# Transposing the two normalised f16 arrays of each token group by DMA instead of on the matrix engine

**Profiler page.** How to read it: one execution, slowest core, us unless ns; L and a number is a source line. 1 busy time by engine, 2 the same in 40 slices (tenths; PEclk the granted TensorE clock), 3 DMA queues, 4 the chain that set the end, 5 groups by cost and what they waited for, 6 DMA issues and landing times.

```text
span 1699.3 us, 46101 instructions
## 1 busy us (share of the span) xinstructions
PE 1416.2 (83%) x14831; PEld 1206.2 (71%) x14832; DVE 1058.6 (62%) x2840; ACT 846.2 (50%) x1480; POOL 704.2 (41%) x993
## 2 busy tenths in 40 slices
PE   4882478788888888888752599999999999999996
PEld 3782256566666666666641398988889898988996
DVE  3563468888888888888858544444444444444443
ACT  1211356766666666666641255444544454445443
POOL 1000245565666666666543333333333333333331
PEclk9896688999999999999965599999999999999998
DMA  9983123221111111111220011111111111111110
GB/s 224 306 214 109 38 57 101 83 92 46 49 57 56 57 51 57 51 57 51 76 89 14 19 37 42 36 42 39 40 37 42 38 39 38 41 40 41 38 41 12
DMA packets 76564, 110.39 MB, mean 65 GB/s; under 512 B 8785, under 2 KB 62494, under 8 KB 76375
## 3 DMA queue, kind: packets, MB, share of 16 engines
q1 hardware_dynamic: 61256, 72.92, 14.7%
q0 software_dynamic: 12304, 34.28, 6.8%
q10 hardware_dynamic: 2944, 2.42, 0.6%
HBM read 80.56 MB, written 36.16 MB: 69 GB/s over the span
## 4 chain that ended last, share of the span: by engine, by line
PE 60%; DVE 12%; ACT 8%; issue 8%; POOL 1%; DMA 0%; DVEq 0%; ACTq 0%; POOLq 0%
PE ps L1563 20%; PE ps L1422 7%; PE ps L1583 7%; PE ps L1584 6%; PE ps L1585 6%; PE ps L1444 5%; PE ps L1586 2%; DVE arena L486 2%; DVE arena L1090 2%; PE ps L1572 2%; PE ps L1426 2%; DVE arena L1075 1%; DVE arena L1074 1%; ACT arena L804 1%; PE ps L1503 1%
## 5 line engine op out<-in xcount | busy, mean ns | idle before, releaser
L904 ACT ACTIVATE arena<-ps,inv_h 128x768 f32<-128x768 f32 x194 | 172.8, 891 | 372.4 <-PE ps L1563 372.4
L1563 PE MATMUL ps<-arena,w_all 128*128 128x128 f16 (+1 forms) x5820 | 349.3, 220 | 3.2 <-ACT arena L904 2.7
L1563 PEld LDWEIGHTS ps<-arena,w_all 128*128 128x128 f16 (+3 forms) x5820 | 332.2, 98 | 13.1 <-issue 2.8
L1583 PE MATMUL ps<-w_all,arena 128*128 128x192 f16 (+1 forms) x1164 | 287.8, 247 | 2.9 <-DVE arena L1346 2.9
L1585 PE MATMUL ps<-w_all,arena 128*128 128x192 f16 (+1 forms) x1164 | 286.9, 247 | 0.0
L1584 PE MATMUL ps<-w_all,arena 128*128 128x192 f16 (+1 forms) x1164 | 286.9, 247 | 0.0
L729 POOL DMA_INDIRECT out_dram<-arena x97 | 102.5, 1056 | 401.3 <-DVE arena L1341 386.3
L1339 DVE SCALAR_TENSOR_TENSOR arena<-ps,arena 128x192 f32<-128x192 f32 x97 | 40.5, 418 | 276.7 <-PE ps L1586 276.7
L1346 DVE SCALAR_TENSOR_TENSOR arena<-arena,g_scale 128x768 f16<-128x768 f32 x194 | 191.6, 1029 | 2.0 <-ACT arena L907 2.0
L907 ACT ACTIVATE arena<-arena,g_scale 128x768 f16<-128x768 f32 x194 | 181.4, 935 | 7.9
L1444 PEld LDWEIGHTS ps<-arena 128*128 128x128 f32 x1080 | 131.9, 195 | 47.3 <-DVE arena L486 27.8
(11 more groups left out here) (263 smaller groups left out, 2990.9 us busy)
## 6 DMA issues: line engine op xcount, KB each, us to landing
ffn_rows<-arena SPq DMA_DIRECT2D x30, 577.5 KB, 3.3
arena<-h_rows SPq DMA_DIRECT2D x60, 288.0 KB, 3.2
arena<-in_L_ffn_W_dram SPq DMA_DIRECT2D x18, 576.0 KB, 6.2
w_all<-in_x_dram SPq DMA_DIRECT2D x16, 588.0 KB
arena<-in_L_ffn_W_dram SPq DMA_DIRECT2D x18, 384.0 KB, 3.6
arena<-in_L_ffn_W_dram SPq DMA_DIRECT2D x36, 192.0 KB, 4.6
h_rows<-in_txt_dram POOLq DMA_DIRECT2D x1, 6144.0 KB, 31.6
h_rows<-w_all SPq DMA_DIRECT2D x16, 147.0 KB
```

The lines of the kernel that those rows point to most:

```text
L904: act.activation(g32[i].rearrange("p (b f) -> p b f", b=2), ps[:, bank:bank + 2, 0:384], ACT.Gelu, scale=inv_h[:, 0:1]).then_inc(gelu_done ...
L1563: last = nc.tensor.matmul(o, lhs, r, start=m == 0, stop=m == 4)
L1583: nc.tensor.matmul(o, hi, wc(W2hi), start=c == 0, stop=False)
```

**Starting point.**

- time, median of 3 runs: 1701.81 us (1694.21 to 1702.83)
- span of the profiled execution: 1699.3 us
- PE busy in the whole span: 1416.2 us (83%)
- DVE, ACT, POOL busy in the whole span: 1058.6, 846.2, 704.2 us
- PE, DVE, ACT, POOL busy between 500 and 600 us: 86.3, 86.4, 70.1, 64.8 us of 100
- busy share of the 16 DMA engines between 500 and 600 us: 0.18
- PE busy between 1000 and 1650 us (expert stage): 639.6 us of 650

**Computes.**

```python
h = tok_ref(x, W, b)                      # (16, 196, 192)
h = concatenate([h, txt], axis=1)         # (16, 708, 192)
h = h + attn_ref(layernorm(h), W_in, ...)     # layernorm(h) @ W_in: 192 x 902, scan, gate, norm, @ W_out
h = h + ffn_ref(layernorm(h), Ws, bs, W1, b1, W2, b2)   # router: layernorm(h) @ Ws, 192 x 9; best expert
```

**Modification.** The TensorE transposes of `xn_h` and `rows_h` into PSUM and the two ScalarE copies that brought them back are gone. In their place, the sync engine issues three transposing DMAs per array and group, each 128 x 384 f16 from on-chip memory to on-chip memory. One ScalarE copy per array and group stays (`copy_hi`). The sync engine's step has the transposes behind the load of `h` and ahead of the store of finished rows and the load of the residual.

```diff
+            def turn(dst, src, done):
+                for k in range(GT):
+                    sp.dma_start_transpose(dst[:, k], src[:, k, 0:PK]).then_inc(done, 16)
+
+            def turn_x(group):
+                at_least(sp, xhi_done, group.n + 1)
+                at_least(sp, xlo_done, group.n + 1)
+                at_least(sp, proj_mm, 4 * group.n)
+                turn(xT, xn_h, x_turned[group.par])
+
+            def turn_n(group):
+                at_least(sp, nhi_done, group.n + 1)
+                at_least(sp, nlo_done, group.n + 1)
+                at_least(sp, lg_mm, group.n)
+                turn(nT, rows_h[group.par], n_turned[group.par])
...
             def step(group):                                   # sync engine
                 if valid(group.shift(2)):
                     load_h(group.shift(2))
+                if valid(group.shift(1)):
+                    turn_x(group.shift(1))
+                if valid(group.shift(-2)):
+                    turn_n(group.shift(-2))
                 if valid(group.shift(-3)):
                     store_rows(group.shift(-3))
                 if valid(group.shift(-1)):
                     load_res(group.shift(-1))
...
-                def move_split(AC, DD, E, sem_):               # ScalarE
-                    act.activation(AC, ps[:, 0, 0:384].bitcast(f16)..., ACT.Copy).then_inc(sem_, 1)
-                    src = ps[:, 1, 0:192].bitcast(f16).rearrange("p (k t) -> p k t", k=GT)
-                    act.activation(DD, src, ACT.Copy).then_inc(sem_, 1)
-                    act.activation(E[0:DK1], src[0:DK1], ACT.Copy).then_inc(sem_, 1)
+                def copy_hi(T, E, sem_):
+                    act.activation(E[0:DK1], T[0:DK1, :, 1], ACT.Copy).then_inc(sem_, 1)
 
                 tanh(0)
                 if valid(p3):
-                    at_least(act, t3_mm, p3.n + 1)
+                    act.wait_ge(n_turned[p3.par], 16 * GT * (p3.j + 1))
                     at_least(act, lg_mm, p3.n)
-                    move_split(nAC, nD, nE, t3_ev)
+                    copy_hi(nT, nE, t3_ev)
...
                 tanh(3)
                 if valid(nxt):
-                    at_least(act, t1_mm, nxt.n + 1)
+                    act.wait_ge(x_turned[nxt.par], 16 * GT * (nxt.j + 1))
                     at_least(act, proj_mm, 4 * nxt.n)
-                    move_split(xAC, xDD, xE, t1_ev)
+                    copy_hi(xT, xE, t1_ev)
...
-                    split_T(xn_h, t1_mm)                       # TensorE, behind y_tile(2)
...
-                    split_T(rows_h[pp.par], t3_mm)             # TensorE, end of the step
```

More of the change, by code:

```diff
@@ L218, in build_kernel @@
         ar = Area(STAGE)
+        xT = ar.take(GT * 3 * P // 2).bitcast(f16).rearrange("p (k a t) -> p k a t", k=GT, a=3)
+        nT = ar.take(GT * 3 * P // 2).bitcast(f16).rearrange("p (k a t) -> p k a t", k=GT, a=3)
         k3 = lambda ap, w: ap.rearrange("p (k w) -> p k w", w=w)
@@ L226, in build_kernel @@
         xn_h = k3(ar.take(GT * D).bitcast(f16), PK)
-        xAC = ar.take(GT * P).bitcast(f16).rearrange("p (a k t) -> p a k t", a=2, k=GT)
-        xDD = ar.take(GT * P // 2).bitcast(f16).rearrange("p (k t) -> p k t", k=GT)
         xE = ar.take(GT * P // 2).bitcast(f16).rearrange("p (k t) -> p k t", k=GT)
@@ L233, in build_kernel @@
         n32 = k3(ar.take(GT * D), D)
-        nAC = ar.take(GT * P).bitcast(f16).rearrange("p (a k t) -> p a k t", a=2, k=GT)
-        nD = ar.take(GT * P // 2).bitcast(f16).rearrange("p (k t) -> p k t", k=GT)
         nE = ar.take(GT * P // 2).bitcast(f16).rearrange("p (k t) -> p k t", k=GT)
@@ L321, in build_kernel @@
         ld_experts = sem("ld_experts")
-        settled_v, settled_g = sem("settled_v"), sem("settled_g")
+        settled_v, settled_g, settled_s = sem("settled_v"), sem("settled_g"), sem("settled_s")
         prep_v = sem("prep_v")
@@ L342, in build_kernel @@
         xlo_done = sem("xlo_done")
-        t1_mm = sem("t1_mm")
+        x_turned = sems("x_turned", 2)
         t1_ev = sem("t1_ev")
@@ L372, in build_kernel @@
         nlo_done = sem("nlo_done")
-        t3_mm = sem("t3_mm")
+        n_turned = sems("n_turned", 2)
         t3_ev = sem("t3_ev")
@@ L554, in store_rows @@
                 sp.dma_start(ffn_rows[bass.ds(row0, GT * P), :].rearrange("(k p) d -> p k d", p=P), rows[group.par]).then_inc(st_rows[group.par], 16)
+            def turn(dst, src, done):
[3 more added lines that the diff above has]
+                at_least(sp, xhi_done, group.n + 1)
+                settle(sp, settled_s)
+                at_least(sp, xlo_done, group.n + 1)
+                settle(sp, settled_s)
+                at_least(sp, proj_mm, 4 * group.n)
+                settle(sp, settled_s)
+                turn(xT, xn_h, x_turned[group.par])
+            def turn_n(group):
+                at_least(sp, nhi_done, group.n + 1)
+                settle(sp, settled_s)
+                at_least(sp, nlo_done, group.n + 1)
+                settle(sp, settled_s)
+                at_least(sp, lg_mm, group.n)
+                settle(sp, settled_s)
+                turn(nT, rows_h[group.par], n_turned[group.par])
             def step(group):
@@ L824, in move_y @@
                     act.activation(yT[:, k, :], ps[:, T2_BANK[k], 0:384], ACT.Copy).then_inc(t2_ev, 1)
-                def move_split(AC, DD, E, sem_):
-                    act.activation(AC, ps[:, 0, 0:384].bitcast(f16).rearrange("p (a k t) -> p a k t", a=2, k=GT), ACT.Copy).then_inc(sem_, 1)
-                    src = ps[:, 1, 0:192].bitcast(f16).rearrange("p (k t) -> p k t", k=GT)
-                    act.activation(DD, src, ACT.Copy).then_inc(sem_, 1)
-                    act.activation(E[0:DK1], src[0:DK1], ACT.Copy).then_inc(sem_, 1)
+                def copy_hi(T, E, sem_):
+                    act.activation(E[0:DK1], T[0:DK1, :, 1], ACT.Copy).then_inc(sem_, 1)
                 tanh(0)
                 if valid(p3):
-                    at_least(act, t3_mm, p3.n + 1)
+                    act.wait_ge(n_turned[p3.par], 16 * GT * (p3.j + 1))
                     at_least(act, lg_mm, p3.n)
-                    move_split(nAC, nD, nE, t3_ev)
+                    copy_hi(nT, nE, t3_ev)
                 if valid(prv):
@@ L845, in step @@
                     at_least(act, ln1_p, 4 * (nxt.n + 1))
-                    at_least(act, t1_mm, nxt.n)
                     at_least(act, xlo_done, nxt.n)
+                    if valid(group):
+                        act.wait_ge(x_turned[group.par], 16 * GT * (group.j + 1))
                     for k in range(GT):
@@ L1398, in step @@
                 par = group.par
[L1400 to L1407, removed]
                 def proj(group, q):
@@ L1413, in proj @@
                     if q == 0:
-                        at_least(pe, t1_ev, 3 * (group.n + 1))
+                        at_least(pe, t1_ev, group.n + 1)
+                        pe.wait_ge(x_turned[group.par], 16 * GT * (group.j + 1))
                         at_least(pe, t2_ev, 3 * (group.n - 1) - 1)
@@ L1418, in proj @@
                     at_least(pe, silu_done, 4 * group.n + q - 1)
-                    for m, (T, W, n) in enumerate(((xAC[:, 0], WiA, P), (xAC[:, 0], WiB, P), (xAC[:, 1], WiA, P), (xDD, WiD, P), (xE, WiE, E_ROWS))):
+                    for m, (T, W, n) in enumerate(((xT[:, :, 0], WiA, P), (xT[:, :, 0], WiB, P), (xT[:, :, 2], WiA, P), (xT[:, :, 1], WiD, P), (xE, WiE, E_ROWS))):
                         if q < 3:
@@ L1425, in proj @@
                                 c0 = PROJ + i * D_STATE
-                                last = nc.tensor.matmul(ps[0:D_STATE, b + i, 0:384], W[0:n, c0:c0 + D_STATE], T[0:n].rearrange("p k t -> p (k t)"),
+                                last = nc.tensor.matmul(ps[0:D_STATE, b + i, 0:384].rearrange("p (k t) -> p k t", k=GT), W[0:n, c0:c0 + D_STATE], T[0:n],
                                                         start=m == 0, stop=m == 4)
@@ L1453, in step @@
                 proj(group, 1)
-                if valid(pp) or valid(p3):
-                    at_least(pe, t1_ev, 3 * (min(group.n, GROUPS - 1) + 1 if isinstance(group.n, int) else group.n + 1))
                 if valid(p3):
-                    at_least(pe, t3_ev, 3 * (p3.n + 1))
+                    at_least(pe, t3_ev, p3.n + 1)
+                    pe.wait_ge(n_turned[p3.par], 16 * GT * (p3.j + 1))
+                    at_least(pe, h2_done, 3 * (p3.n + 1))
+                    at_least(pe, lg_read, p3.n)
                     for k in range(GT):
                         o = ps[:, 0, 384 + k * EXPERTS:384 + (k + 1) * EXPERTS]
-                        for m, (T, W) in enumerate(((nAC[:, 0, k], WsA[:, :]), (nAC[:, 0, k], WsB[:, :]), (nAC[:, 1, k], WsA[:, :]),
-                                                    (nD[:, k], WsD[:, :]), (nE[0:E_ROWS, k], WsE[0:E_ROWS, :]))):
+                        for m, (T, W) in enumerate(((nT[:, k, 0], WsA[:, :]), (nT[:, k, 0], WsB[:, :]), (nT[:, k, 2], WsA[:, :]),
```

(6 more changed lines are left out.)

**Estimate beforehand.** Latency inside the group loop was taken to bound the kernel: +2.3 and +3.6 us less about 0.9 absorbed, +5.0 us a group times 30 groups, +150 us, giving 1850 us, between 1745 and 2010 us; chance of slower 0.88.

**Effect.** Slower: a run takes 9.2% more time than it did.

| | before | after |
|---|---|---|
| median of 4 runs each | 1700.19 us | 1856.44 us (1850.32 to 1859.89) |
| ratio | | 1.0918, 95% interval 1.0885 to 1.0951 |
| profiled execution: span | 1699.3 us | 1856.8 us |
| PE, DVE, ACT, POOL busy, 500 to 600 us | 86.3, 86.4, 70.1, 64.8 | 74.4, 66.1, 45.1, 48.7 |
| mean PEclk, 500 to 600 us | 0.98 | 0.85 |

The change costs 156 us, nearly all of it in the group stage; the expert stage is the same. In the profiled executions the group stage runs from 171 us (the first of the first projections) to 882 us (end of the last output projection) before, and from 175 to 1036 us after; what follows takes 817 and 820 us. No engine is busier there than before: all four are idler, which is how a latency in a loop looks.

The account below looks back on a forecast made before the run.

Parts of the forecast that it names:

- no engine bounds the group stage: Group stage: no engine is full, one group takes 20.86 us, and latency inside the loop across TensorE, ScalarE and VectorE sets the time.
- the 18 short transposes and four copies taken away: Group stage: work taken off TensorE and ScalarE was claimed not to be what counts.
- The time from the first of three DMAs to the use of their data: Three transposing DMAs per array: taken as 5.5 us, with no profile row showing a transposing DMA.
- floor of 4.0: Three issues in sequence, then a plain load's 3.2 us: about 4 us; the two places then give about +87 us, 1789 us.
- ceiling of 9.6: Three full plain-load latencies one after another, 9.6 us; the kernel would then take over 2050 us.
- The place where x is transposed: Last projection to the next group's first: shared xT, DMAs and copies put it at 615.3 instead of 613.02, +2.3 us.
- The place where rows_h is transposed: Before the decay's Exp on ScalarE: waiting for the DMAs moves it to 622.3 instead of 618.75, +3.6 us.
- absorbed by slack and saved work: Both places lie in one loop: about 0.9 us was taken off their sum, leaving +5.0 us a group.
- +5.0 us a group times 30 groups: Group stage: the two places less the absorbed part, over 30 groups, give +150 us.
- the store and the residual's load behind the transposes in the sync queue: Sync queue: both now stand behind the transposes, called a smaller threat, with no size given.
- data there after 2.5 us both waits would be hidden: Rival at both places: the three DMAs overlap, the loop loses about 1 us of copies a group, about 1672 us; faster 0.07.

**Why the prediction was right, and which step of it failed.**

1. That no engine bounds the group stage and that latency inside its loop sets the time: right. After the change all four engines are idler, and the period rose from 21.3 to 27.3 us.

2. That the 18 short transposes and four copies taken away would be worth little: right as to the full change. Nothing of them shows in its turn of the loop, where every stretch is as long as before or longer. They are hidden there, not worth nothing: with the same DMAs issued and no engine waiting for their data, the first projection came 3.6 us after the third scan burst in the mean, against 4.6 in the kernel before.

3. The time from the first of three DMAs to the use of their data was put at 5.5 us, between a floor of 4.0 (three plain issues, then a plain load's 3.2 us) and a ceiling of 9.6. Measured: 5.0 us. The parts were different from the floor's: each transposing DMA held the sync queue for 1.2 us, not 0.4, and the data was there 2.4 us after the start of the last issue, not 3.2. With plain DMAs of the same blocks in their place it took 3.3 us, and the kernel 1770.9 instead of 1856.4 us.
   The Trainium skill, Advanced Engine Details and Errata, section X-Bar Transpose (TRN2), says that transposing DMAs are as fast as regular ones on this chip. For three blocks of 96 KB the runs here show otherwise: 5.0 against 3.3 us, most of the difference (1.4 us) on the issuing queue.

4. The place where x is transposed, between the last projection of a group and the first of the next: +2.3 us predicted, +1.9 measured (4.62 to 6.56 us; +2.0 in the mean). The step is right; y_tile(2) begins by its row at 608.40 us, not 608.45, which changes nothing.

5. The place where rows_h is transposed, ahead of the decay's Exp on ScalarE: +3.6 us predicted, +3.1 measured from the first projection to the output projection (6.52 to 9.60 us; +2.7 in the mean). Both places came out under their terms, as the 5.5 us was 0.5 too long.

6. "I let about 0.9 us be absorbed by slack and saved work": wrong in sign, and the step of the prediction that failed. Nothing was absorbed; behind the output projection 1.4 us came on top in the turn shown, 1.2 us a group in the mean. Two causes lie there side by side. After 2.2 us of idle time of TensorE its granted clock fell from 1.0 to 0.5, and the output projection took 4.85 instead of 3.17 us. And the product that forms the scan matrix took VectorE 2.58 instead of 0.96 us in every second group, where GpSimd's product of the same kind had started 0.05 us ahead of it. Either alone lengthens the stretch from the output projection to the first scan burst, 3.6 to 3.8 us before: with only the slow projection it is 4.7 us in the groups after, with only the slow product 4.9 to 5.2, with both 4.9, with neither 3.4.
   The Trainium skill, SBUF — State Buffer, section SBUF: two separate sides, says that a VectorE instruction with two inputs in SBUF, beside a GpSimd instruction that reads SBUF, needs a port pair that the two engines share as an exclusive lock, held by whoever starts first for the whole instruction. The trace agrees: GpSimd's product takes 1.82 us, and VectorE's, started 0.05 us behind it, 2.58, which is the rest of that and its own 0.96; where VectorE is 0.04 us ahead it takes 0.96, and GpSimd's 2.61. Of the 300 pairs in the ten kernels measured, VectorE's took 0.96 us in all 219 where it started first and about 2.58 in all 81 where GpSimd's did.

7. +5.0 us a group times 30 groups: the sum of 150 us stands near the measured 156 because two errors cancel, which was luck. A group in the steady part costs 6.0 us more, and 156 / 6.0 is only about 26 groups' worth; at both ends of the stage the pipeline fills and drains, and not every group pays the full price.

8. That the store and the residual's load behind the transposes in the sync queue are a smaller threat: right for this kernel. With the store put ahead of rows_h's transposes it took 1853.2 us. They are a limit just beneath: with the waits for the transposed data taken away the kernel took 1758.5 us, and 1741.0 with the store first as well.

9. That with data there after 2.5 us both waits would be hidden: by the prediction's own sum the second would not quite be, 616.35 + 2.5 + 0.48 = 619.3 against 618.75 us. It did not come to that, as the three issues alone took 3.8 us.

The main cause of the 156 us is the round trip of 5.0 us from issuing three transposing DMAs to using their data, at two places of a loop in which each group's next step waits for it. Two runs carry this. With the same DMAs issued, but no engine waiting for what they bring, 98 us came back (1758.5 us). With plain DMAs, whose round trip is 1.7 us shorter, 86 us came back (1770.9 us), where 1.7 x 2 x 26 is 88.

The two places do not add up. With x alone transposed by DMA the kernel took 111 us more than before, with rows_h alone 97, with both 156. With x alone, dummy matmuls in TensorE's gap brought 1807.7 down to 1756.6 us; of the 2.7 us a group that came back, 1.0 was the first projection at full clock, and 1.7 lay behind the output projection, where VectorE's product was fast again in every group (0.96 us) and TensorE no longer idled 2.0 us for it. With both, dummies in both gaps brought only 1856.4 down to 1847.8, hardly clear of the noise, since the faster first projection ends in the wait for rows_h's DMAs, and VectorE's product stayed slow in every second group.

The lower clock follows TensorE's idle time. VectorE's slow product is not a consequence of the waits for the DMAs: it stands in every second group of the steady part in all kernels with DMAs but one, also where no engine waits for their data; the one without it is x alone with dummy matmuls. What turns the order was not tested.

Open: of the full change's loss about 60 us are still there when nobody waits for the DMAs' data. The order on the sync queue explains 17 to 21 of them, in the kernel without the waits. The last 40 us were not tested. The trace of the kernel with no waits and the store first shows them as 2.3 us a group over before: 1.5 less ahead of the first projection, 2.2 more from there to the output projection, where TensorE waits for VectorE's decay values, and 1.5 more from the output projection to the third scan burst, where VectorE's product takes 2.58 us in every second group and TensorE waits 2.0 us for it.

**What to carry to other kernels.**

Moving a short transpose from an engine to a DMA pays only where the round trip fits between producer and user: here it was 5.0 us and a copy of 0.5, against about 2.5 us by TensorE and ScalarE (low part ready at 616.35 us, last copy, L831, done at 618.86), inside a loop with little slack. Price each place by itself, from "source ready" to "first use", and ask whether a single destination buffer, as xT here, keeps the DMA from starting earlier: x's low part (L675) was ready at 615.34 us, and the first of its DMAs started at 618.66, behind the last projection. A second xT was not tried. Costs of two places in one loop can hide each other, so halves of a change measured alone may add up to more than the whole. And look whether a kernel without the suspected wait is really back to the old pace everywhere: here VectorE's product stayed slow in every second group, and only the trace told.

**What the runs showed of the hardware that was not expected.**

- A transposing DMA of 128 x 384 f16 from on-chip memory to on-chip memory held the sync queue for 1.18 to 1.26 us, a plain one of the same block for 0.47 to 0.6 us; from the start of the last issue the data was there in 2.4 and 2.0 us.
- TensorE's idle time of 4.35 us a group took the granted clock to 0.5 and nearly doubled the next projection, 3.37 against 1.81 us. 48 matmuls with unused results, 4.1 us long, kept it at 1.0; 51 us came back when only x was transposed by DMA, part of it through the order of VectorE and GpSimd.
- VectorE's product of 128 x 768 f32 with both inputs in on-chip memory takes 0.96 us where it starts first, be it by 0.03 us, and 2.58 where GpSimd's product of the same form starts 0.05 us ahead, in all 300 pairs of the ten kernels. The loss of 1.6 us made TensorE idle 2.0 us, and its clock fell behind that: 13.0 us for a stretch of 9.9.
